# Gates of two expert feed-forward stages: widened by DMA from gate rows, or transposed by TensorE in every step

### What is the reference?

```python
# layer 2: 16 experts of 128 units, two chosen per token
topw, topi = jax.lax.top_k(softmax(log_sigmoid(x @ gate_weight.T)), 2)
wdense = zeros((t, 16)).at[arange(t)[:, None], topi].add(topw / (sum(topw) + 1e-20))
z = einsum('th,ehi->tei', x, w_up)
a = square(maximum(z, 0.0))
y = einsum('tei,eih->th', a * wdense[:, :, None], w_down)

# layer 3: 8 experts of 176 units, two chosen per token, and a shared one of 704 units
h = silu(einsum('th,ehi->eti', x, w_gate)) * einsum('th,ehi->eti', x, w_up)
routed = einsum('eth,te->th', einsum('eti,eih->eth', h, w_down), combine)
shared_out = sigmoid(x @ shared_gate_w)[:, None] * shared
```

### Which lines change?

The DMAs, the preamble and `gate_rows` are gone. In every step TensorE itself makes the widened gates, with four 128 x 128 transposes (one for each 128 tokens) between the up matmuls and the down matmuls of the step, into a new PSUM tile `side`, which VectorE's first multiplication reads in place of `wide`. In f2 the transposed operand is one column of the gates, broadcast over 128 columns by its access pattern. In f3, VectorE writes a table `blocks` once (one entry for 16 hidden units, since 176 and 704 are multiples of 16), and in every step ScalarE repeats eight entries of it for each token 16 times (128 x 512 elements) into `wide`, an SBUF tile with three buffers, two steps ahead. The stage before f3 writes the shared gate into a tile of its own.

```diff
--- before.py
+++ after.py
@@ -1093,7 +1093,11 @@
                 ch.link(nc.vector.reciprocal(T.ternary[:], T.ternary[:]))
 
 
-def feed_forward(nc, T, name, NTL, kind, w, gates=None, rows_of=None, prepare=None, raw=None, ternary=False, out=None, norms=NG):
+BLK = 16
+EX, SH = 8 * 176 // BLK, 704 // BLK
+
+
+def feed_forward(nc, T, name, NTL, kind, w, weigh=None, blocks=None, prepare=None, raw=None, ternary=False, out=None, norms=NG):
     parts = 1 if kind == "relu2" else 2
     up_cols = parts * D
     TOTAL = NG * NTL
@@ -1110,55 +1114,31 @@
         xn, sq = sb("xn", [P, NC, D]), sb("sq", [P, NC, D])
         mean, var, rstd = sb("mean", [P, NC]), sb("var", [P, NC]), sb("rstd", [P, NC])
         pg, py = psum("pg", [P, 2, parts, GRP]), psum("py", [P, 2, GRP])
+        side = psum("side", [P, 2, GRP]) if weigh or blocks is not None else None
         flip = psum("flip", [P, 2, GRP]) if out is None else None
-        WIDE = 4
-        gT = copies = gate_rows = wide = None
-        if gates is not None:
-            gT, gate_rows, wide = psum("gT", [P, 2, GRP]), sb("gate_rows", [P, B * S]), sb("wide", [P, WIDE, GRP])
-            copies = sb("copies", [P, NT, P])
-            repeated = sem("repeated")
-            wide_loaded = [sem(f"wide_loaded{i}") for i in range(WIDE)]
-            gates_turned, rows_ready = sem("gates_turned"), sem("rows_ready")
-            landed, wide_at = [0] * WIDE, []
-            for n in range(TOTAL):
-                landed[n % WIDE] += 16 * len(rows_of(n % NTL))
-                wide_at.append(landed[n % WIDE])
+        wide = sb("wide", [P, 3, NC, P]) if blocks is not None else None
         loaded = [sem(f"loaded{t}") for t in range(NTL)]
-        g_loaded, prepared, stored = sem("g_loaded"), sem("prepared"), sem("stored")
-        up_mm, act_ready, hid_ready, y_part, added = sem("up_mm"), sem("act_ready"), sem("hid_ready"), sem("y_part"), sem("added")
+        g_loaded, prepared, expanded, stored, summed, sum_mm = (sem("g_loaded"), sem("prepared"), sem("expanded"), sem("stored"),
+                                                                 sem("summed"), sem("sum_mm"))
+        widened = sem("widened")
+        up_mm, wide_mm, act_ready, hid_ready, y_part, added = (sem("up_mm"), sem("wide_mm"), sem("act_ready"), sem("hid_ready"),
+                                                               sem("y_part"), sem("added"))
         dve_steps, centred, squared, var_ready, rstd_ready = sem("dve_steps"), sem("centred"), sem("squared"), sem("var_ready"), sem("rstd_ready")
         xn_ready, turned, copied = sem("xn_ready"), sem("turned"), sem("copied")
         with nc.Block() as block:
 
             @block.sync
             def _(sp):
-                def widen(n):
-                    g, t = divmod(n, NTL)
-                    sp.wait_ge(rows_ready, g + 1)
-                    for row, p0, p1 in rows_of(t):
-                        sp.dma_start(wide[p0:p1, n % WIDE, :], bc(gate_rows[p0 + row:p1:E2, g * GRP:(g + 1) * GRP], 1, E2)).then_inc(wide_loaded[n % WIDE], 16)
-
                 if raw is not None:
                     sp.dma_start(gs[:], raw[1]).then_inc(g_loaded, 16)
                 for t in range(0 if ternary else NTL):
                     sp.dma_start(ws[:, t], w[t]).then_inc(loaded[t], 16)
                     if raw is not None:
                         sp.dma_start(qs[:, t], raw[0][t]).then_inc(loaded[t], 16)
-                    if gates is not None and t < WIDE:
-                        widen(t)
-
-                def store(g):
-                    sp.wait_ge(added, g + 1)
-                    sp.dma_start(out.rearrange("(t p) d -> p t d", p=P)[:, g * NC:(g + 1) * NC], T.x[:, g * NC:(g + 1) * NC]).then_inc(stored, 16)
-
-                if gates is not None:
-                    for n in range(WIDE, TOTAL):
-                        sp.wait_ge(hid_ready, n - WIDE + 1)
-                        widen(n)
-                        if out is not None and n % NTL == 2 + WIDE and n >= NTL:
-                            store(n // NTL - 1)
                 if out is not None:
-                    store(NG - 1)
+                    for g in range(NG):
+                        sp.wait_ge(added, g + 1)
+                        sp.dma_start(out.rearrange("(t p) d -> p t d", p=P)[:, g * NC:(g + 1) * NC], T.x[:, g * NC:(g + 1) * NC]).then_inc(stored, 16)
                     sp.wait_ge(stored, 16 * NG)
 
             @block.tensor
@@ -1182,14 +1162,6 @@
                             last = nc.tensor.transpose(flip[:, kd, j * P:(j + 1) * P], xn[:, j, kd * P:(kd + 1) * P], T.ident[:])
                         last.then_inc(turned, 1)
 
-                if gates is not None:
-                    for g in range(NG):
-                        pe.wait_ge(repeated, g + 1)
-                        if g >= 2:
-                            pe.wait_ge(rows_ready, g - 1)
-                        for j in range(NC):
-                            last = nc.tensor.transpose(gT[:, g % 2, j * P:(j + 1) * P], copies[:, g * NC + j], T.ident[:])
-                        last.then_inc(gates_turned, 1)
                 for n in range(TOTAL):
                     g, t = divmod(n, NTL)
                     if g == 0:
@@ -1204,6 +1176,13 @@
                             last = nc.tensor.matmul(pg[:, n % 2, a, :], ws[:, t, a * D + kd * P:a * D + (kd + 1) * P], T.xnT[:, kd, g * GRP:(g + 1) * GRP],
                                                     start=(kd == 0), stop=(kd == KD - 1))
                     last.then_inc(up_mm, 1)
+                    if side is not None:
+                        if blocks is not None:
+                            pe.wait_ge(widened, n + 1)
+                        for k in range(NC):
+                            column = weigh(g * NC + k, t) if weigh else wide[:, n % 3, k]
+                            last = nc.tensor.transpose(side[:, n % 2, k * P:(k + 1) * P], column, T.ident[:])
+                        last.then_inc(wide_mm, 1)
                     if n >= 2:
                         down(n - 2)
                     if out is None and g and t == TURN:
@@ -1226,16 +1205,25 @@
                         act.wait_ge(turned, KD * g + kd + 1)
                         nc.scalar.activation(T.xnT[:, kd, g * GRP:(g + 1) * GRP], flip[:, kd, :], ACT.Copy).then_inc(copied, 1)
 
-                if gates is not None:
-                    for g in range(NG):
-                        act.wait_ge(gates_turned, g + 1)
-                        nc.scalar.activation(gate_rows[:, g * GRP:(g + 1) * GRP], gT[:, g % 2], ACT.Copy).then_inc(rows_ready, 1)
+                def widen(m):
+                    g, t = divmod(m, NTL)
+                    if m >= 3:
+                        act.wait_ge(wide_mm, m - 2)
+                    w8 = blocks[:, g * NC:(g + 1) * NC, t * P // BLK:(t + 1) * P // BLK]
+                    nc.scalar.activation(wide[:, m % 3].rearrange("p c (b i) -> p c b i", i=BLK), bc(w8, 3, BLK), ACT.Copy).then_inc(widened, 1)
+
+                if blocks is not None:
+                    act.wait_ge(expanded, 1)
+                    widen(0)
+                    widen(1)
                 for n in range(TOTAL):
                     g, t = divmod(n, NTL)
                     act.wait_ge(up_mm, n + 1)
                     if n >= 2:
                         act.wait_ge(hid_ready, n - 1)
                     nc.scalar.activation(act1[:, n % 2], pg[:, n % 2, 0, :], func).then_inc(act_ready, 1)
+                    if blocks is not None and n + 2 < TOTAL:
+                        widen(n + 2)
                     if out is None and g and t == 2:
                         square(g - 1)
                     if out is None and g and t == TURN:
@@ -1246,10 +1234,6 @@
 
             @block.gpsimd
             def _(pool):
-                if gates is not None:
-                    for g in range(NG):
-                        own = slice(g * NC, (g + 1) * NC)
-                        nc.gpsimd.tensor_copy(copies[:, own].rearrange("p t (c e) -> p t c e", e=E2), bc(gates[:, own], 2, P // E2)).then_inc(repeated, 1)
                 if out is None:
                     for g in range(norms):
                         pool.wait_ge(var_ready, g + 1)
@@ -1284,6 +1268,10 @@
                     dve.wait_ge(rstd_ready, g + 1)
                     nc.vector.tensor_tensor(xn[:], xn[:], bc(rstd[:], 2, D), ALU.mult).then_inc(xn_ready, 1)
 
+                if blocks is not None:
+                    nc.vector.tensor_copy(blocks[:, :, 0:EX].rearrange("p t (e c) -> p t e c", e=E3), bc(T.w3[:], 3, EX // E3))
+                    nc.vector.tensor_copy(blocks[:, :, EX:EX + SH], T.shared[:, :, 0:1].to_broadcast([P, NT, SH]))
+                    nc.vector.memset(blocks[:, :, EX + SH:], 0.0).then_inc(expanded, 1)
                 if raw is not None:
                     dve.wait_ge(g_loaded, 16)
                 if prepare is not None:
@@ -1301,11 +1289,11 @@
                     if n >= 3:
```

(28 more changed lines are left out.)

### What does the profiler show before the change?

How to read it: one execution, slowest core, us unless ns; L and a number is a source line. 1 busy time by engine, 2 the same in 40 slices (tenths; PEclk the granted TensorE clock), 3 DMA queues, 4 the chain that set the end, 5 groups by cost and what they waited for, 6 DMA issues and landing times. The chain is left out here.

```text
span 5375.5 us, 137854 instructions
## 1 busy us (share of the span) xinstructions
PE 5138.4 (96%) x58178; PEld 3409.5 (63%) x58178; DVE 3245.2 (60%) x7448; ACT 2734.8 (51%) x5940; POOL 1905.7 (35%) x2361
## 2 busy tenths in 40 slices
PE   6999999999999989999999998999898999999999
PEld 3666666666666665777777654333365677677555
DVE  6899999999999963444444327665254444444222
ACT  5887888878888842555555411566522222222111
POOL 4888888888888840000000002000000111111000
PEclk8999999999999989999999997999899999999999
DMA  1000000000000000000000000000232212121322
GB/s 32 7 8 12 8 7 7 8 7 8 12 7 25 3 2 12 11 13 15 11 13 9 28 0 8 1 1 1 84 75 65 70 62 70 63 69 69 97 59 50
DMA packets 52286, 149.16 MB, mean 28 GB/s; under 512 B 5592, under 2 KB 10968, under 8 KB 51672
## 3 DMA queue, kind: packets, MB, share of 16 engines
q1 hardware_dynamic: 51672, 140.35, 8.6%
HBM read 103.63 MB, written 2.10 MB: 20 GB/s over the span
## 5 line engine op out<-in xcount | busy, mean ns | idle before, releaser
L719 POOL TENSOR_TENSOR d_kq<-d_kq,d_tot 128x512 f32<-128x512 f32 x448 | 526.8, 1176 | 93.1 <-PE d_lpd L323 63.6
L825 DVE SCALAR_TENSOR_TENSOR d_qkv<-d_fr,d_wts,d_qkv 128x509 f32<-128x509 f32 (+2 forms) x576 | 426.9, 742 | 33.6 <-ACT d_qkv L663 16.2
L2031 DVE TENSOR_REDUCE r_nm<-r_ps 128x2 f32<-128x1024 f32 x256 | 307.7, 1222 | 141.2 <-PE r_ps L1850 141.0
L1256 POOL TENSOR_TENSOR f1rstd<-f1var,mhalf 128x4 f32<-128x4 f32 x4 | 4.0, 1010 | 1090.1 <-DVE f1var L1281 1090.1
L312 PE MATMUL d_fr<-xnT,d_wts 128*128 128x512 f32 x768 | 371.2, 607 | 10.4 <-DVE d_qkv L825 5.3
L2129 PE MATMUL e_pj<-xnT,e_wts 128*128 128x512 f32 x768 | 348.5, 603 | 12.0 <-DMA e_wts<-in_w3all 10.2
L1951 ACT ACTIVATE r_pT<-r_ps 128x512 f32<-128x512 f32 x512 | 275.0, 598 | 147.0 <-PE r_ps L1858 146.3
L723 POOL TENSOR_TENSOR d_kF<-d_kF,d_tot 128x256 f32<-128x256 f32 x448 | 306.0, 683 | 114.5 <-PE d_lpd L323 109.5
L1482 PEld LDWEIGHTS c_po<-c_pT,c_vt 128*128 128x128 f32 x2304 | 294.7, 191 | 21.0 <-ACT c_pT L1547 9.3
L1585 DVE TENSOR_TENSOR c_sc<-c_sc,c_mask 128x128 f32<-128x128 f32 x256 | 76.6, 299 | 382.8 <-PE c_sc L1437 382.8
L1482 PE MATMUL c_po<-c_pT,c_vt 128*128 128x128 f32 x2304 | 301.9, 276 | 0.2
(11 more groups left out here) (502 smaller groups left out, 13202.1 us busy)
## 6 DMA issues: line engine op xcount, KB each, us to landing
e_wts<-in_w3all SPq DMA_DIRECT2D x64, 897.0 KB, 4.5
f2wide<-f2gate_rows SPq DMA_DIRECT2D x64, 256.0 KB
f3wide<-f3gate_rows SPq DMA_DIRECT2D x40, 256.0 KB
d_wts<-in_headw SPq DMA_DIRECT2D x16, 583.5 KB
c_wqo<-in_wqo SPq DMA_DIRECT2D x32, 256.0 KB
f3ws<-in_f3w SPq DMA_DIRECT2D x17, 384.0 KB, 7.1
f2ws<-in_f2s SPq DMA_DIRECT2D x16, 256.0 KB, 5.4
f2qs<-in_f2q SPq DMA_DIRECT2D x16, 256.0 KB, 8.0
```

The source lines that it names most:

```text
L719: return nc.gpsimd.tensor_tensor(v, v, bc(bc(by_pair(u, lv)[:, :, 0], 2, h), 1, 2), ALU.mult)
L825: return nc.vector.scalar_tensor_tensor(into, fr[:, x // 2, 0:GRP - 3 + i], tap(u, x, i), into, ALU.mult, ALU.add)
L2031: nc.vector.tensor_reduce(nm[:, t % 2, half, 4 * j + i0:4 * j + i0 + 2], ps[:, row_pair(row - 1):row_pair(row - 1) + 2], AX, ALU.max).then ...
```

### What were the times without the change?

| what | value |
|---|---|
| median of 3 executions | 5384.55 us (5377.27 to 5385.87) |
| the profiled execution, its span | 5377.27 us, 5375.5 us |
| TensorE (PE) busy | 5138.4 us, 96% |
| VectorE (DVE), ScalarE (ACT), GpSimd (POOL) busy | 60%, 51%, 35% |
| granted TensorE clock, mean | 0.979 |
| `f2wide<-f2gate_rows` | 64 issues of 256 KB |
| `f3wide<-f3gate_rows` | 256 KB each where one issue covers a tile |
| `f2ws`, `f2qs`: weights of f2 | 16 issues of 256 KB each |
| `f3ws`: weights of f3 | 17 issues of 384 KB |
| TensorE idle before `f3pg`, in all of f3 | 2.3 us |

### What did the forecast say?

The prediction took TensorE, busy nearly all the time in f2 and f3, to set the pace. Its terms, 57.4 - 9 - 1 = +47 us, gave 5432 us, 0.9% slower, range 5420 to 5445.

### Faster or slower?

Run time went up by 0.74%.

The changed kernel took 5423.92 us (median of 4 executions, 5420.83 to 5429.38), beside 5385.1 us before: a ratio of 1.0074, 95% interval 1.006 to 1.0087, so 38.8 us slower. The experiments further down are set beside 21 executions of the kernel before with a median of 5382.86 us (5377.54 to 5391.21).

The account below looks back on a forecast made before the run.

Parts of the forecast that it names:

- the forecast's three terms: Whole kernel: 57.4 us added by transposes, less 9 us back in f2 and 1 us back in f3.
- the cost of the transposes: Steps of f2 and f3: four transposes cost 0.435 us on TensorE, so 132 steps add 57.4 us.
- the gain in f3: Start of f3: of 2.3 us of TensorE idle time, 1 us comes back.
- the gain in f2: First group of f2: weights land sooner without the gates' traffic, some transposes fall into remaining waits; 9 us back.
- The cost of a transpose: TensorE in f2 and f3: 0.109 us each, from eight existing transposes that took 0.87 us before the next matmul.
- the dearer 0.53 us a step: Steps of f2 and f3: a broadcast operand or change from short to long passes may cost this; 5445 us.
- the way to a faster kernel: Transposes hide under weight loads at no cost and all 15 us of idle time go: 5370 us; faster given 0.02.
- ScalarE's widening and VectorE's reading from PSUM are hidden: f3's added 128x512 ScalarE copy per step and the PSUM source of VectorE's product stay within those engines' idle time.
- removing the preamble: Ahead of the first steps: the gates' turning runs while the first weights load; its removal gives nothing by itself.
- The term that was too small: First group of f2: 9 us come back at the start when the gates' DMA traffic goes.
- TensorE's 12.7 us of waits: First group of f2: TensorE waits behind VectorE's preparation, which itself waits 19.6 us for weights.

### Why was the prediction right, and which term was too small?

The main cause of the slowdown is the time that the new transposes take on TensorE, which was already the busy engine in both stages: 160.00 of 160 us and 339.32 of 341 us before, at a granted clock of 1.00. With the transposes taken out of all but the first two steps of each stage, and all the rest of the change in place, the kernel took 5365.95 us, 58 us less than the changed kernel's 5423.92 (128 steps of 0.44 us make 56) and 16.9 us less than the kernel before, with steps back at 3.44 us (from 3.88) in f2 and 5.16 us (from 5.60) in f3.

The Trainium skill's page "TensorE: Matmul & The Clock Gate" (Part 4: PE-mode transpose) has about 275 ns for a 128x128 transpose in bfloat16 inside a kernel; the records of the float32 ones here are as long, 273 ns each, but they overlap, and a step grew by 0.44 us for four. By that figure taken as a cost, 132 steps would have added an estimated 145 us (132 x 4 x 0.275); the measurement has 58.

Point by point:

- The forecast was 5432 us, 0.9% slower, with a range of 5420 to 5445; measured were 5423.92 us, 0.74% slower. The time fell into the lower part of the range: of the forecast's three terms, the cost of the transposes and the gain in f3 were met within a microsecond, and the gain in f2 was 8 us too small.
- The cost of a transpose, 0.109 us, was taken from eight that stood in the same loop between the same matmuls, read from start to start. The new ones cost 0.44 us for four, so 132 steps are 58.1 us where 57.4 were forecast. A broadcast operand in f2 and an SBUF tile in f3 cost the same, so the dearer 0.53 us a step that stood for the upper end of the range did not come. Nor did the way to a faster kernel, in which the transposes hide under the weight loads and cost nothing.
- That ScalarE's widening and VectorE's reading from PSUM are hidden held: VectorE's product took 0.69 us from either memory, and without the transposes the steps were as short as before.
- That removing the preamble (the turning of the gates ahead of each stage's first step) gives nothing by itself held, and there was a small cost that the forecast did not have: the first up matmul of f2 starts 5.7 us after the stage's first DMA before and 5.5 us after, both waiting for weights. But behind the turning of the gates, the up matmuls of f2's first step took 1.98 us at a granted clock of 1.00, and without it, behind 8.4 us of waiting, 3.78 us at 0.50; the records of the other kernels with and without the turning are as long. The gain at the start, below, is net of this.
- f3 was to give back 1 us. It grew by 29.0 us where the transposes make 29.9, so 0.9 came back; with f3 alone changed it grew by 26.65, which suggests a scatter of some 2 us in that start, so the closeness of 0.9 to 1 is in part luck. The kernel with f3 alone changed was 25.4 us slower than before.
- The term that was too small is what f2's start gives back, 9 us in the forecast. f2 grew by 11.1 us, where the transposes make 28.2 (64 x 0.44), so about 17 us came back, and the kernel with the transposes taken out was 16.9 us faster than before over all. The forecast took TensorE's 12.7 us of waits, and the half clock beside them, for one thing: late weights behind the gates' traffic, a third of the bytes; its 9 us were an estimate without a sum behind it. The losses were two. Only four of the gates' DMAs stood among the weights; the fifth was issued at 3875.80 us, behind all of them, and the later loss was a wait for these gates themselves, 9.77 us of VectorE and 6.06 us of TensorE (and again 7.11 us of TensorE where only f3 was changed). This is the step that the forecast missed. With the gates' DMAs of f2's steps 4 to 15 (counted from 0, so from the fifth on) left out, f2 took 252.0 us instead of 260.8: that half, 8.8 us, was the wait for the widened gates of step 4, issued behind 32 issues of weights, and a step at half the clock after it. The other half is the start, where the weights were late as the forecast says: three steps took 16.4 us before and 10.8 after, 1.3 us of transposes included, so 6.9 us came back, and VectorE's waits for weights fell from 19.6 to 11.7 us.
- With f2's gates still made by DMA, but issued on ScalarE's queue, the late stall went and the kernel was 8.4 us faster than before, but the first three steps still took 17.4 us. There VectorE waited 11.7 us for weights instead of 19.6, and 7.1 us for the first gates. So the late stall came from the order in the queue, while the start stays slow as long as its gates come by DMA beside the weights, from either queue. What in that (bytes, number of transfers, or the time until the first gates land) weighs most was not separated.

The Trainium skill's page "DMA: Bandwidth & Descriptors" (Queues, rings and completion order) says that the queues of SyncE and ScalarE are rings on the same 16 DMA engines, which take turns between them packet by packet. The runs agree: on a queue of its own the gates' transfer no longer stood behind 32 issues of weights and the late stall was gone, while at the start, with both queues in use, VectorE waited for gates, up to 7.1 us at a time.

### What carries over to other kernels?

- Work moved onto an engine that is busy for all of a steady loop costs its full cadence, and a cheap way to know that cadence is to find the same operation in the same loop and read from its start to the start of what follows, not the length of its record.
- When a transfer goes, ask which instruction waited for that transfer itself, apart from the traffic that it makes: here the one stall that was read over, a small DMA issued behind a whole stage's weights, cost 8.8 us, against 6.9 us for the late weights at the start.
- A DMA that is needed every few steps should not share a queue with loads that are issued all at once. Moved to another engine's queue, with nothing else changed, it made this kernel 8.4 us faster, while the change that removed it made it 38.8 us slower.

### What did the runs show of the hardware?

This wait of TensorE cost more than its length: behind the 6.06 us wait in f2 of the kernel before, the granted clock was 0.50, 1.2 GHz and the lower of the clock's two levels, for most of one step. Two float32 matmuls of 512 columns (four records) took 3.75 us instead of 1.88, and the step 6.44 us instead of 3.44; so a 6 us stall cost 9 us.

With transposes in every step the granted clock of the steady loops stayed at 1.00. Transposes also stood ahead of a rise of the clock: in the kernel before, TensorE was idle for 3.60 us up to 3850.41 us, then ran only the 16 transposes that turn the gates (granted clock 0.50 from 3850.4 to 3851.5 us, 0.62 from there to 3853.9), and the matmuls that followed at 3855.44 us had 1.00. In the changed kernel, with no transposes in that place, they had 0.50.
